# A routed expert layer: rows sorted by expert into blocks of 128, with plain fp32 products

**Profile.** The page is one execution under the profiler, slowest core; times in us unless marked ns, Lnnn a source line. Parts: engine busy times, 40 slices in busy tenths (PEclk is TensorE's granted clock), DMA queues, the critical chain, the costliest instruction groups (busy, mean ns, idle before and its releaser), DMA issues. The chain is left out here.

```text
span 3327.0 us, 65298 instructions
## 1 busy us (share of the span) xinstructions
PE 3123.0 (94%) x23304; PEld 2822.4 (85%) x23304; DVE 2218.2 (67%) x3434; ACT 1807.6 (54%) x3277; POOL 1818.6 (55%) x1890
## 2 busy tenths in 40 slices
PE   5999999986999999579999999999999999995999
PEld 4999999986999999558888888888888888884998
DVE  5888888874222222547877787777778777875554
ACT  3666666652223232146666666666666666662443
POOL 3888888872434433155556556565655565541332
PEclk9999999996999999789999999999999999996999
DMA  5544444421100100020111111111101111104000
GB/s 140 151 147 145 147 146 145 146 71 38 39 20 19 38 19 0 0 69 30 54 54 45 35 54 54 35 46 54 52 28 54 54 45 35 54 13 152 7 6 11
DMA packets 88460, 203.85 MB, mean 61 GB/s; under 512 B 25408, under 2 KB 64688, under 8 KB 83376
## 3 DMA queue, kind: packets, MB, share of 16 engines
q1 hardware_dynamic: 86288, 202.93, 19.5%
q10 hardware_dynamic: 2112, 0.12, 0.1%
HBM read 184.94 MB, written 14.42 MB: 60 GB/s over the span
## 5 line engine op out<-in xcount | busy, mean ns | idle before, releaser
L1454 DVE TENSOR_TENSOR a_probT<-a_p,a_probT 125x448 fp32r<-125x448 f32 x768 | 459.4, 617 | 155.5 <-ACT a_probT L1387 152.4
L1387 ACT CAST a_probT<-a_p 125x448 fp32r<-125x448 f32 x768 | 396.2, 538 | 255.3 <-PE a_p L1571 251.5
L1448 DVE TENSOR_REDUCE a_mxs<-a_s 112x1 f32<-112x1500 f32 x256 | 439.8, 1718 | 96.2 <-PE a_s L1559 92.7
L1586 PE MATMUL a_o<-a_probT,a_val 125*64 125x224 f32 x3072 | 473.1, 277 | 1.7 <-DVE a_probT L1454 0.9
L1571 PE MATMUL a_p<-ident,a_prob 112*125 112x112 f32 x3072 | 438.6, 274 | 2.5 <-DVE a_probT L1454 2.3
L1571 PEld LDWEIGHTS a_p<-ident,a_prob 112*125 112x125 f32 x3072 | 387.7, 188 | 43.7 <-issue 26.7
L1380 ACT ACTIVATE a_prob<-a_s,a_mxs 112x1500 f32<-112x1500 f32 x256 | 389.8, 1523 | 15.6 <-DVE a_mxs L1448 14.5
L1586 PEld LDWEIGHTS a_o<-a_probT,a_val 125*64 125x64 f32 x3072 | 337.8, 136 | 38.0 <-issue 24.5
L742 POOL TENSOR_TENSOR e_hT_lo<-e_h,e_hT_hi 128x448 fp32r<-128x448 f32 x144 | 167.7, 1164 | 353.4 <-ACT e_hT_hi L789 353.4
L438 POOL TENSOR_TENSOR l_rows_lo<-l_raw,l_rows_hi 125x512 fp32r<-125x512 f32 x192 | 273.2, 1423 | 105.1 <-ACT l_rows_hi L473 105.1
L1304 POOL TENSOR_TENSOR a_two<-a_picked 64x224 f32<-64x224 f32 x128 | 84.2, 658 | 433.5 <-DVE a_picked L1466 433.5
(11 more groups left out here) (279 smaller groups left out, 9297.7 us busy)
## 6 DMA issues: line engine op xcount, KB each, us to landing
l_rawT<-in_ctxT SPq DMA_DIRECT2D x32, 1500.0 KB, 6.2
a_rawT<-in_ctxT SPq DMA_DIRECT2D x32, 1500.0 KB, 6.2
l_raw<-in_ctx SPq DMA_DIRECT2D x32, 1344.0 KB
e_gu_in<-in_L_ffn_w_gate_up SPq DMA_DIRECT2D x8, 1024.0 KB, 5.0
W_hi<-w_out_hi SPq DMA_DIRECT2D x32, 192.0 KB, 2.4
W_lo<-w_out_lo SPq DMA_DIRECT2D x32, 192.0 KB, 2.4
l_raw<-in_ctx SPq DMA_DIRECT2D x32, 156.0 KB
e_down_in<-in_L_ffn_w_down SPq DMA_DIRECT2D x8, 512.0 KB, 5.8
```

Of the source, the lines that this page charges most:

```text
L1387: act.copy(p_target(j, f, 0), p_source(i)).then_inc(p_hi[i], 1)
L1448: dve.tensor_reduce(mxs[:, j:j + 1], s_bank[0:TT, :, 0:GW], AX.XY, ALU.max, negate=True).then_inc(max_done, 1)
L1454: dve.tensor_tensor(p_target(j, f, 1), p_source(i), p_target(j, f, 0).bitcast(F32), ALU.subtract).then_inc(p_read[i], 1)
L1586: mm = pe.matmul(o_bank[0:2 * PW, at:at + 2 * TT], flat(val[:, ch, j, :, :]), flat(probT[j % 2][:, ch, :, :]), start=(ch == 0), stop=(ch = ...
```

**Timings so far.**

- time, median of 3: 3326.16 us (3323.58 to 3329.7)
- profiled execution: 3329.43 us, span 3327.0 us
- TensorE (PE) busy: 3123.0 us, 94% of the span
- PE weight loads (PEld) busy: 2822.4 us, 85%
- VectorE (DVE) busy: 2218.2 us, 67%
- ScalarE (ACT) busy: 1807.6 us, 54%
- GpSimd (POOL) busy: 1818.6 us, 55%
- DMA: 203.85 MB, 61 GB/s in the mean
- load of one expert's first weights, 1024 KB: 5.0 us from issue to landing

**Computes.**

```python
x = x + tanh(g_ffn[0]) * _L0_ffn_ref(_layernorm(x), ...)

def _L0_ffn_ref(hidden_states, gate_w, w_gate_up, w_down, shared_gate_up, shared_down):
    x = hidden_states.reshape(-1, orig_shape[-1])
    shared_out = _silu_and_mul(x @ shared_gate_up) @ shared_down
    probs = jax.nn.softmax(x @ gate_w, axis=-1)
    topk_w, topk_i = lax.top_k(probs, K)                       # K = 2, E = 8
    topk_w = topk_w / jnp.sum(topk_w, axis=-1, keepdims=True)
    combine = jnp.sum(jax.nn.one_hot(topk_i, E) * topk_w[..., None], axis=1)
    def body(acc, we):
        wg, wd, cw = we
        return (acc + cw[:, None] * (_silu_and_mul(x @ wg) @ wd), None)
    moe_out, _ = lax.scan(body, jnp.zeros_like(x), (w_gate_up, w_down, combine.T))
    return (moe_out + shared_out).reshape(orig_shape)
```

**Change tried.** The weights of all nine networks (`wall`) are loaded once and stay in SBUF. The shared network runs over 16 tiles of 112 rows; between its tiles the router's softmax, the choice of two experts, and a counting sort run on VectorE, with two small matmuls for the sums over partitions. Each expert's count of rows is rounded up to a multiple of 128. GpSimd scatters each normalised row, with its weight and its destination beside it, twice into a DRAM tensor `sorted_x` by indirect DMA: first all rows for their first choice, then all for their second. This tensor is cleared first. Then 35 blocks of 128 sorted rows are loaded, transposed, sent through the one network that owns the block, weighted, and scattered by indirect DMA to `sorted_y`, from which both contributions of every row are loaded and added to `x`. The place of a block's weights in `wall` is a number that TensorE reads into a register one block ahead. Products are plain fp32, with no split into parts; the stationary operand is now the rows, and the weights move. The core of the diff:

```diff
+WE = KC * 2 * I + IC * D
+XW = D + 2
+NB = 2 * T // P + E - 1
+XB, YB = 6, 3
...
+        wall = c.sb("e_wall", [P, (E + 1) * WE])
+        xn = c.sb("e_xn", [TT, NT, XW])
+        xnT = K["attT"]
+        xb = c.sb("e_xb", [P, XB, XW])
+        xT = c.sb("e_xT", [P, 2, KC, P])
+        sil, h, hT = c.sb("e_sil", [P, 2, I]), c.sb("e_h", [P, 2, I]), c.sb("e_hT", [P, 2, IC, P])
+        y = c.sb("e_y", [P, YB, D])
...
+            def weights(e, gu, down, sem):
+                at = e * WE
+                sp.dma_start(wall[:, at:at + KC * 2 * I].rearrange("p (k n) -> p k n", k=KC), gu).then_inc(sem, 16)
+                sp.dma_start(wall[:, at + KC * 2 * I:at + WE].rearrange("p (k n) -> p k n", k=IC), down).then_inc(sem, 16)
 
             with nc.allow_non_contiguous_dma(reason="router weights, 8 to a row"):
+                sp.dma_start(wr[:, :, :], a["L0_ffn_gate_w"].rearrange("(k p) e -> p k e", p=P)).then_inc(wr_in, 16)
+            weights(E, a["L0_ffn_shared_gate_up"].rearrange("(k p) n -> p k n", p=P),
+                    a["L0_ffn_shared_down"].rearrange("(k p) n -> p k n", p=P), shared_in)
+            sp.wait_ge(iota_done, 6)
+            for b in range(NB):
+                sp.dma_start(sorted_x[b * P:(b + 1) * P, 0:D + 1], blank[:, :]).then_inc(blank_in, 16)
+            with nc.allow_non_contiguous_dma(reason="a row of its own for every padding row"):
+                sp.dma_start(sorted_x[:, D + 1:D + 2].rearrange("(b p) c -> p b c", p=P),
+                             blank_row[:, :].bitcast(F32).unsqueeze(2)).then_inc(blank_in, 16)
+            for e in range(E):
+                weights(e, a["L0_ffn_w_gate_up"][e, :, :].rearrange("(k p) n -> p k n", p=P),
+                        a["L0_ffn_w_down"][e, :, :].rearrange("(k p) n -> p k n", p=P), wall_in)
+            for r in range(2):
+                sp.wait_ge(scattered[r], 16 * NT)
+            for b in range(NB):
+                if b >= XB:
+                    sp.wait_ge(y_out[(b - XB) % YB], 16 * ((b - XB) // YB + 1))
+                sp.dma_start(xb[:, b % XB, :], sorted_x[b * P:(b + 1) * P, :]).then_inc(xb_in[b % XB], 16)
+            for s in range(YB):
+                sp.wait_ge(y_out[s], 16 * len(range(s, NB, YB)))
+            for g in range(NT // 4):
+                for r in range(2):
+                    rows_of = sorted_y[r * T:(r + 1) * T, :].rearrange("(p t) d -> p t d", t=NT)
+                    sp.dma_start(gathered[:, r, 4 * g:4 * g + 4, :], rows_of[:, 4 * g:4 * g + 4, :]).then_inc(y_in[g], 16)
...
+            for r in range(2):
+                if r == 0:
+                    pool.wait_ge(placed, 1)
+                    pool.wait_ge(blank_in, 16 * (NB + 1))
+                else:
+                    pool.wait_ge(scattered[0], 16 * NT)
+                pool.tensor_copy(xn[:, :, D], weight[:, r, :]).then_inc(marked, 1)
+                pool.tensor_copy(xn[:, :, D + 1].bitcast(I32), dest[:, r, :]).then_inc(marked, 1)
+                pool.wait_ge(marked, 2 * r + 2)
+                for t in range(NT):
+                    pool.indirect_dma_start(sorted_x[:, :], bass.IndirectOffsetOnAxis(ap=posi[:, r, t:t + 1], axis=0),
+                                            xn[:, t, :], None).then_inc(scattered[r], 16)
+            for b in range(NB):
+                pool.wait_ge(y_done, NT + b + 1)
+                pool.indirect_dma_start(sorted_y[:, :], bass.IndirectOffsetOnAxis(ap=xb[:, b % XB, D + 1:D + 2].bitcast(I32), axis=0),
+                                        y[:, b % YB, :], None).then_inc(y_out[b % YB], 16)
...
+            for i in range(N + 1):
+                if i == 1:
+                    act.wait_ge(exp_go, 1)
+                    act.activation(pr[:, :, :], key[:, :, :], ACT.Exp).then_inc(exp_done, 1)
+                if i < N:
+                    silu(i)
+                if i >= 1:
+                    turned(i - 1)
...
+            def x_turned(i):
+                b = i - NT
+                dve.wait_ge(x_full, b + 1)
+                if b >= 2:
+                    dve.wait_ge(u_full, i - 1)
+                dve.tensor_copy(xT[:, b % 2, :, :], x_bank[:, 0:KC * P].rearrange("p (k n) -> p k n", k=KC)).then_inc(xT_done, 1)
+            def product(i):
+                dve.wait_ge(sil_done, i + 1)
+                dve.wait_ge(u_full, i + 1)
+                if i >= 2:
+                    dve.wait_ge(tr_full, i - 1)
+                of = tokens(i)
+                dve.tensor_tensor(h[0:of, i % 2, :], sil[0:of, i % 2, :], u_bank[i % 2][0:of, 0:I], ALU.mult).then_inc(h_done, 1)
+            def result(i):
+                dve.wait_ge(d_full, i + 1)
+                if i < NT:
+                    dve.scalar_tensor_tensor(out=K["x"][:, i, :], in0=y_bank[0:TT, 0:D], scalar=K["gate_tanh"][:, 2:3],
+                                             in1=K["x"][:, i, :], op0=ALU.mult, op1=ALU.add).then_inc(y_done, 1)
                 else:
+                    b = i - NT
+                    if b >= YB:
+                        dve.wait_ge(y_out[b % YB], 16 * (b // YB))
+                    dve.tensor_scalar(y[:, b % YB, :], y_bank[:, 0:D], xb[:, b % XB, D:D + 1], None, ALU.mult).then_inc(y_done, 1)
+            for i in range(N + 2):
+                if NT <= i + 1 < N:
+                    x_turned(i + 1)
+                if i < N:
+                    product(i)
+                if i >= 2:
+                    result(i - 2)
+                if i == 0:
+                    softmax()
+                if i == 1:
+                    probabilities()
+                    choose(0)
+                if i == 2:
+                    choose(1)
+                if i == 3:
+                    count()
+                if i == 4:
+                    weigh()
+                if i == 5:
+                    begin()
+                    position()
+                if i == 6:
+                    owners()
+            dve.wait_ge(y_done, N)
+            for r in range(2):
+                if r:
+                    dve.wait_ge(added, NT // 4)
+                for g in range(NT // 4):
+                    dve.wait_ge(y_in[g], 32)
+                    of = K["x"][:, 4 * g:4 * g + 4, :].rearrange("p t d -> p (t d)")
+                    dve.tensor_tensor(of, of, gathered[:, r, 4 * g:4 * g + 4, :].rearrange("p t d -> p (t d)"), ALU.add).then_inc(added, 1)
...
+            def x_turn(i):
+                b = i - NT
+                pe.wait_ge(xb_in[b % XB], 16 * (b // XB + 1))
+                if b:
+                    pe.wait_ge(xT_done, b)
+                else:
+                    pe.wait_ge(placed, 1)
+                for k in range(KC):
+                    mm = pe.transpose(x_bank[:, k * P:(k + 1) * P], xb[:, b % XB, k * P:(k + 1) * P], K["ident"][:, :])
+                mm.then_inc(x_full, 1)
+            def up(i, at):
+                if i >= 2:
+                    pe.wait_ge(h_done, i - 1)
+                if i >= NT:
+                    pe.wait_ge(xT_done, i - NT + 1)
+                x_of = lambda k: xnT[:, k, i * TT:(i + 1) * TT] if i < NT else xT[:, i % 2, k, :]
+                for bank, col, done in ((g_bank, 0, g_full), (u_bank, I, u_full)):
+                    for k in range(KC):
+                        mm = pe.matmul(bank[i % 2][0:tokens(i), 0:I], x_of(k), wall[:, bass.ds(at + k * 2 * I + col, I)],
+                                       start=(k == 0), stop=(k == KC - 1))
+                    mm.then_inc(done, 1)
+            def turn(i):
+                pe.wait_ge(h_done, i + 1)
+                if i >= 2:
+                    pe.wait_ge(hT_done, i - 1)
+                of = tokens(i)
                 for j in range(IC):
+                    mm = pe.transpose(tr_bank[i % 2][:, j * P:j * P + of], h[0:of, i % 2, j * P:(j + 1) * P], K["ident"][0:of, 0:of])
+                mm.then_inc(tr_full, 1)
+            def down(i, at):
+                pe.wait_ge(hT_done, i + 1)
+                if i:
+                    pe.wait_ge(y_done, i)
+                for j in range(IC):
+                    mm = pe.matmul(y_bank[0:tokens(i), 0:D], hT[:, i % 2, j, 0:tokens(i)],
+                                   wall[:, bass.ds(at + KC * 2 * I + j * D, D)], start=(j == 0), stop=(j == IC - 1))
                 mm.then_inc(d_full, 1)
 
+            def weights_of(i):
+                if i < NT:
+                    return NR
+                return pe.value_load(offset[0:1, i - NT:i - NT + 1], min_val=0, max_val=(E - 1) * WE)
+            pe.wait_ge(shared_in, 32)
+            at = {0: weights_of(0)}
+            for i in range(N + 2):
+                if NT <= i + 1 < N:
+                    x_turn(i + 1)
+                if i == NT:
+                    pe.wait_ge(wall_in, 2 * E * 16)
+                if i + 1 == NT:
+                    pe.wait_ge(offsets_set, 1)
+                if i < N:
+                    up(i, at[i])
+                if i + 1 < N:
+                    at[i + 1] = weights_of(i + 1)
+                if i == 0:
```

(142 more changed lines are left out.)

147 lines of the change are left out of this document (56 added, 91 removed).

**Estimate beforehand.** TensorE was taken as the limit of the expert stage; 791 + 10 + 90 + 20 + 204 + 10 + 30 = 1155 us in place of 1371, 216 us less. Predicted 3110 us, range 3070 to 3170.

**Effect.** Run time went down by 7.8%.

The changed kernel takes 3068.77 us (median of 4, 3064.7 to 3072.92), against 3327.22 us of the kernel before in the same comparison: ratio 0.9224, 95% interval 0.9207 to 0.9241, 258 us less. The profiled span fell from 3327.0 to 3063.0 us.

A forecast was written before the change was run, and what follows sets the result against it.

The forecast's parts named there:

- The main mechanism: Expert stage, 793 to 1371 us: TensorE is the limit; rows fall from 16128 to 1792 shared plus 4480 sorted, 39%.
- the wait for the sort: Before the first block: scatters end about 912 us, shared tiles near 893 us, so TensorE waits some 20 us.
- the register: In the 35 blocks: register loads and address steps add 0.3 us a block, 10 us.
- start of router and shared tiles: Start of the stage's sum: 791 us.
- router: Router product on TensorE in the expert stage: about 10 us.
- 16 shared tiles: Shared network on TensorE: 5.6 us a tile, 90 us in the sum.
- 35 blocks: Sorted rows on TensorE: 5.8 us a block with two more transposes, 204 us in the sum.
- from the last block to the next stage: End of the stage: drain 5 us, store landing 3 us, 3.7 MB back 18 us, and adds: 30 us together.
- The price of the products: Tiles and blocks: a plain fp32 product takes two 0.379 us records, without overlap 0.43 us per 256 columns; 294 us.
- The strongest way to slower: Sort and blocks: 67 indirect DMAs take 8 us each, GpSimd sets the pace, about 3376 us in all; slower 0.03.

**Why the prediction was right in direction and came out too slow.**

**What made the kernel faster.** Expert networks run over 6272 rows (1792 shared, 35 x 128 sorted) in place of 16128 (9 x 1792), on an engine that was and stays the limit: TensorE's expert products take 300 us, the router's among them, in place of 556 us. The plain fp32 product works against that: with it alone in the kernel before, the low parts left out and no rows sorted, the kernel took 3458.66 us, 131 us more, TensorE being busy 684 in place of 553 us. At that price 39% of the rows and the added transposes make 295 us; 292 us were found. The Trainium skill, FP8 and Floating Point Precision, TensorE Precision Notes, counts true fp32 as "4 passes through PE array". No trace here shows passes; that the plain product costs 684 / 553 = 1.24 times the three split passes is near the 4 / 3 of that count, and below it, since a split pass takes 0.12 us per 256 columns and a quarter of a plain product 0.11 us.

**The forecast's sum, term by term.** It put the end of the stage at 1155 us; it came at 1112.3 us, and the kernel took 3068.77 us where 3110 us had been said, just below the range of 3070 to 3170 us. The main mechanism, TensorE's work, was right; the terms beside it were too large, and all terms together by 43 us. No row had priced a scatter, a small VectorE step or a register read: these were estimates without a measured length behind them, and the terms built on them, the wait for the sort and the register, make 29 of the 43 us.

| term | forecast, us | measured, us |
|---|---|---|
| start of router and shared tiles | 791 | 781.5 |
| router | 10 | 7.5 |
| 16 shared tiles | 90 | 88 |
| TensorE's wait for the sort | 20 | 0.75 |
| 35 blocks | 204 | 203.4 |
| register and address steps | 10 | 0 |
| from the last block to the next stage | 30 | 31.0 |

**The price of the products was right.** Tiles and blocks were worked out from two fp32 records less their overlap, 294 us in all, and came within 3 us of the measured 292. The overlap of 0.16 us was taken from split products; the plain ones have the same, a record of 592 ns every 0.43 us. Each block is on the path: 8 more made the kernel 44.8 us slower, and the last store 46.4 us later, 5.8 us each.

**The term that failed most: the sort.** It was said to end near 912 us, some 20 us after TensorE had run out of shared tiles. The VectorE steps ended at 826 and not at 855 us, since most of the small steps take 0.16 to 0.29 us and fit between the tiles' own work, and a scatter left every 1.25 and not every 1.5 us. So the first block's rows were there at 871.9 us, 0.75 us after TensorE could use them. The wait was as short as that even though the rows were due earlier than assumed: the program puts the first block's transposes ahead of the last shared tile's products, at 871.1 us, and not at the end of the tiles, at 877.9 us. The assumption that the sort lies on the path was right, only just: a third round of scatters, which put the first block off by 21.3 us, made the kernel 22.4 us slower, and scatters begun 14.5 us earlier gained no more than 2 us. In the kernel with the third round the wait also cost the clock, which the forecast's 20 us left out: after TensorE had waited 22.7 us, its granted clock was 0.64 in the mean of the next 6.9 us, first at the lower of its two levels, 1.2 GHz, then at 2.4 GHz, and the last shared tile took 2.4 us longer.

**The term that should not have been added: the register.** Eight address steps of 46 ns a block are there, 0.37 us, near the estimate; but TensorE's queue makes them while matmuls run. With constant places and no register read (some blocks then go through the wrong expert), blocks still came every 5.82 us, and the time (3065.75 us) is not apart from the changed kernel's. Work was added to a chain that it does not lengthen.

**The term that was missed: the earlier start.** The forecast began the sum at 791 us, where the old router began (793), less 2 us; the products began at 781.5 us. The removed weight split also freed VectorE: in the kernel before, two of its 16 normalisations last 4.90 and 2.42 us in place of 0.4 us, beside GpSimd operations of 4.63 and 2.39 us. With GpSimd's split held back until VectorE is done, the kernel before takes 3321.34 us, 6 us less, and all 16 last 0.41 us. This is what the Trainium skill describes in SBUF — State Buffer, Who interferes with whom: VectorE in some modes and GpSimd share a port pair, and of two instructions that want it "the other fully blocks". The trace agrees: GpSimd's operations last as long without the normalisations beside them (4.67 and 2.36 us), VectorE's two end 0.15 us behind them, and the wait stands inside VectorE's records. Which port was held no trace shows. The split held back shortens the way from the first normalisation to the first router product from 20.2 to 13.7 us; in the changed kernel the way to the first network product is 7.9 us. That second step fits the low parts of the rows, eight VectorE operations of 0.62 us between the transposes, which are no longer made; no run takes them out alone.

**The end of the stage came out, with errors that offset.** From the last block to the next stage 30 us had been said and 31.0 were measured: the drain took 6.3 us and not 5, the last store landed in 2.5 and not 3, the rows came back in 15.3 and not 18, and the last five adds and the barrier took 6.9 where 4 were left for the adds.

**The strongest way to slower** that the forecast named, 8 us for each indirect DMA, did not come: they leave every 1.25 us in a row, 0.97 us each in the blocks, where GpSimd then waits 4.85 us for the next.

**What to carry to other kernels.**

When work leaves a saturated engine, sum what is left on that engine by records of the same form, and put the engine's other new duties (address steps, a register read) into the sum only where it would wait for them. A side chain that starts early, such as a sort under the shared network, needs both ends priced step by step: here its 90 us ran beside 90 us of cover, where the forecast had 121 us beside 102 and counted the difference as a wait. Price each step from a row. The stretch with no work for the limiting engine is worth filling: two of 16 shared tiles moved behind the last block, with a sort begun earlier to pay for it, took the kernel to 3055.61 us. With the last adds ordered by group as well it took 3053.87 us, which is not apart from that, though the trace shows 2.5 us.

**What the hardware showed that was not expected.**

One column of the cleared rows, 17.5 KB written as 4480 separate elements, took 11.6 us to land, and SyncE's first issue of weights behind it lasted 8.3 us; the issue of the shared weights had lasted 0.46 us. The issues of the changed kernel (KB each, us to landing), SyncE's timeline, and two stretches:

```profile
e_wall<-in_L_ffn_w_gate_up SPq DMA_DIRECT2D x8, 1024.0 KB, 14.5
...
sorted_y<-e_y,e_xb POOLq DMA_INDIRECT x35, 2.4
...
sorted_x<-e_blank_row SPq DMA_DIRECT2D x1, 17.5 KB, 11.6
```

```profile
768.41 0.46 SPq L737 DMA_DIRECT2D sorted_x<-e_blank_row  x1
768.91 8.30 SPq L726 DMA_DIRECT2D e_wall<-in_L_ffn_w_gate_up  x1
```

```profile
769.00:780.00 11.00, 5.55 (x28) 4.47 (x28) 6.76 (x34) 3.03 (x6) 2.93 (x1) 0.52 1.10 94
781.50:792.40 10.90, 10.90 (x72) 8.88 (x72) 0.69 (x1) 3.13 (x3) 0.00 (x0) 0.88 1.05 390
```

The DMA engines are full in both stretches, at 94 GB/s with the elements among them and at 390 GB/s with weights alone. The Trainium skill, DMA: Bandwidth & Descriptors, Specifications, asks for 512 B and more in a piece for full rate; the trace agrees. No run leaves the column out, so that it alone held the issue back is not shown. Here it cost nothing: TensorE never waited for the weights of the blocks.

A block's indirect store of 128 KB lands after a median of 2.4 us. The Trainium skill, DMA: Bandwidth & Descriptors, Anatomy of one DMA, gives 2.0 us and the bytes at 436 GB/s for a DMA that GpSimd issues, by that estimate 2.3 us; the trace agrees.
